# Setup operations of a linear-attention block: spread over the tiles of its first stage, and normalized x written where it is kept

### Which function is being tuned?

```python
xn = _layernorm(x, norm_scale, norm_bias)          # x: (2, 2048, 512)
q = xn @ Wq + bq
k = xn @ Wk + bk
v = xn @ Wv + bv
k = jnp.where(mask, -jnp.inf, k);  v = jnp.where(mask, 0.0, v)
# 16 heads of 32 columns
q = jax.nn.softmax(q, axis=-1)                     # over the columns of a head
k = jax.nn.softmax(k, axis=2)                      # over the rows of the sequence
attn = jnp.einsum('bhse,bhsd->bhed', k, v)
y = jnp.einsum('bhtd,bhed->bhte', q, attn)
emb_out = jax.nn.silu(emb) @ film_emb_W + film_emb_b
scale, shift = jnp.split(emb_out, 2, axis=-1)
h = _layernorm(y, film_norm_scale, film_norm_bias) * (1.0 + scale[:, None, :]) + shift[:, None, :]
return x + jax.nn.silu(h) @ film_out_W + film_out_b
```

### Which lines change?

- The normalization writes straight to `z32`, the transposes read it there, and ScalarE's copy (`z_keep`) and its semaphore go. Waits that stood before that copy now stand on VectorE.
- The row for k is now made by four matmuls of raw Wk against `nb` spread over rows (`nb_broadcast` on ScalarE, four operations of 128x128), put before the second transpose; before, ScalarE multiplied, VectorE summed, and one matmul followed. The row for q is made as before. The row for v and the other vectors' transpose move from tile 3 to tile 7.
- Scaling Wv, the high and low parts of Wo and the sums for v are put one operation to a tile into tiles 2 to 11 of ScalarE's and GpSimd's streams. The embedding's load moves to ScalarE's queue and its Silu to the start of ScalarE's stream; its split moves from VectorE to GpSimd; so does the masked copy of the v row.
- TensorE runs 11 matmuls of the identity (128x128), whose result is not read, before the first transpose of x. Its loop and ScalarE's and GpSimd's over the tiles of stage 1 are written out (TensorE's in both batches, the others in the first).
- The transposes of the embedding's product and the five VectorE operations on it move from before the attention matrix to after `attend(0, 0)` and `y_out(0, 0)`.

```diff
@@ sync: loads of x
-                    sp.wait_ge(t_done, n0 + i - 1)
-                    sp.wait_ge(z_kept, n0 + i - 1)
+                    sp.wait_ge(z_ready, n0 + i - 1)
                     load_x(b, i, u)
@@ gpsimd
+            def split_emb():
+                pool.wait_ge(emb_ready, B)
...
+            def cv_masked():
+                pool.wait_ge(cv_s, 2)
+                g.tensor_tensor(cvm[:, :, :],
...
                 if b == 0:
                     rstd_x(0, 0)
                     rstd_x(1, 1)
+                    split_emb()
                     rstd_x(2, 0)
-                    nb_sum(1, "q")
+                    for c in range(1, C):
+                        nb_sum(0, nbW_q, c)
                     rstd_x(3, 1)
                     q_shift(0, 0)
-                    nb_sum(2, "v", range(1, 2))
...
-                for i in range(2, last):
+                for i in range(2, 4 if b else TILES - 4):
                     rstd_x(i + 2, i % 2)
-                    if b == 0 and i == 2:
-                        nb_sum(2, "v", range(2, C))
-                    if b == 0 and 3 <= i < 5:
-                        w_low_parts("o", 2 * C, (i - 3) * C // 2)
                     q_norm(i - 1, 1 - i % 2)
                     q_shift(i, i % 2)
+                    if b == 0 and 3 <= i <= 5:
+                        nb_sum(1, nbW_v, i - 2)
+                    if b == 0 and i == 7:
+                        cv_masked()
+                    if b == 0 and 8 <= i <= 11:
+                        wo_low_part(i - 8)
@@ scalar
+            act.dma_start(emb_s[:, :, :], emb.rearrange("b (p c) -> p b c", c=EC)).then_inc(emb_in, 16)
             act.wait_ge(consts, 1)
             a.activation(eps_c[:, :], ones[:, 0:1], ACT.Copy, scale=LN_EPS).then_inc(pow_s, 1)
+            act.wait_ge(emb_in, 16)
+            for batch in range(B):
+                a.activation(emb_g[:, :, batch], emb_s[:, batch, :], ACT.Silu).then_inc(emb_ready, 1)
+            def nb_broadcast():
+                act.wait_ge(vec_ready, 1)
+                for c in range(C):
+                    a.activation(nb_rows[:, c, :], ones[:, :], ACT.Copy, scale=nb_c[:, c:c + 1]).then_inc(nb_rows_s, 1)
...
                 if b == 0:
+                    nb_broadcast()
                     zT_high(0, 0)
                     high_parts("k")
-                    z_keep(0, 0)
                     zT_high(1, 1)
-                    z_keep(1, 1)
                     high_parts("q")
-                    nb_times("k")
-                    nb_times("q")
-                    z_keep(2, 0)
+                    for c in range(C):
+                        nb_times("q", nbW_q, c)
                     zT_high(2, 0)
-                    nb_times("v")
...
-                    z_keep(i + 2, u)
...
+                for i in range(2, 6 if b else TILES - 4):
+                    p1_step(i, i % 2)
                     if b == 0 and i == 2:
+                        nb_times("v", nbW_v, 0)
+                        nb_times("v", nbW_v, 1)
+                    if b == 0 and 3 <= i <= 4:
+                        nb_times("v", nbW_v, i - 1)
+                    if b == 0 and 4 <= i <= 7:
+                        scale_v(i - 4)
+                    if b == 0 and 7 <= i <= 10:
+                        wo_high_part(i - 7)
@@ vector
-                v.tensor_scalar(z_at(b, i, u), z_at(b, i, u), mv[:, slot, 0:1], rstd[:, slot:slot + 1],
+                v.tensor_scalar(z32[:, i, :], x_at(b, i, u), mv[:, slot, 0:1], rstd[:, slot:slot + 1],
                                 ALU.subtract, ALU.mult).then_inc(z_ready, 1)
...
-                    for c in range(1, C):
-                        dve.wait_ge(nbW_s, c + 1)
...
-                        v.tensor_tensor(nbW["k"][:, 0, :], nbW["k"][:, 0, :], nbW["k"][:, c, :],
-                                        ALU.add).then_inc(nbsum_s, 1)
@@ tensor
+            def bias_rows_k(bank):
+                pe.wait_ge(nb_rows_s, C)
+                for c in range(C):
+                    pe.wait_ge(w_in["k"][c], 16)
+                    last = nc.tensor.matmul(PS[:, bank, :], nb_rows[:, c, :], w_raw["k"][:, c, :], start=c == 0,
+                                            stop=c == C - 1)
+                last.then_inc(cps_done, 1)
...
+            def warm(n):
+                for _ in range(n):
+                    nc.tensor.matmul(PS[:, 1, 0:P], ident[:, :], ident[:, :], start=True, stop=True)
...
             pe.wait_ge(ident_s, 2)
+            warm(5)
             pe.wait_ge(vec01_in, 32)
             nc.tensor.transpose(PS[:, 7, 0:2 * C], vec_rows, ident[0:2 * C, 0:2 * C]).then_inc(vecT, 1)
+            warm(6)
             transpose_z(0, 0, 0)
...
                 if b == 0:
+                    bias_rows_k(6)
                     transpose_z(0, 1, 1)
...
-                    bias_rows(0, "k", 6)
                     transpose_z(0, 2, 0)
                     project_q(1, 1)
-                    bias_rows(1, "q", 7)
+                    bias_rows_q(7)
...
                 def p1_step(i, u):
+                    if b == 0 and i == 8:
+                        pe.wait_ge(cv_s, 2)
                     transpose_z(b, i + 1, 1 - u)
                     project_k(i, u)
+                    if b == 0 and i == 7:
+                        vectors_and_cv(5)
                     transpose_e(i - 2, u)
                     project_q(i, u)
...
-                with pe.Fori(2, TILES // 2 - 2) as pair:
-                    for u in range(2):
-                        p1_step(pair * 2 + u, u)
+                for i in range(4, TILES - 4):
+                    p1_step(i, i % 2)
...
                 attend(0, 0)
+                if b == 0:
+                    for c in range(2 * C):
+                        last = nc.tensor.transpose(PS[:, 5, c * 2 * B:(c + 1) * 2 * B],
...
```

More of the change, by code:

```diff
@@ L116, in cond_block @@
         bkq_b = {"k": z32[:, 8, :], "q": z32[:, 9, :]}
-        nbW = {"k": z32[:, 4:8, :], "q": eq[:, 4:8, :], "v": k32[:, 4:8, :]}
+        nb_rows = z32[:, 4, :].rearrange("p (c t) -> p c t", c=C)
+        nbW_q = [eq[:, 4 + c, :] for c in range(C)]
+        nbW_v = [z32[:, tile, :] for tile in (15, 14, 10, 11)]
         vec_rows = z32[0:2 * C, 12, 0:P]
@@ L143, in cond_block @@
         vec01_in, qsum_s, en_ready = sem("vec01_in"), sem("qsum_s"), sem("softmax_q")
-        vecT, vec_ready, nbW_s, nbsum_s, cps_done, ckq_s, cv_s = (
-            sem(n) for n in ("vecT", "vec_ready", "nb_times_w", "nb_sum", "c_ps_done", "ckq_s", "cv_s"))
+        vecT, vec_ready, nb_rows_s, nbW_s, nbsum_s, cps_done, ckq_s, cv_s = (
+            sem(n) for n in ("vecT", "vec_ready", "nb_rows_s", "nb_times_w", "nb_sum", "c_ps_done", "ckq_s", "cv_s"))
         next_in = [sem("next_x_in_0"), sem("next_x_in_1")]
@@ L148, in cond_block @@
             sem(n) for n in ("mneg_s", "emb_ready", "film_row", "filmT", "film_ready"))
-        mv_ready, ve_s, rstd_ready, z_ready, z_kept, te_kept = (
-            sem(n) for n in ("mv_ready", "ve_s", "rstd_ready", "z_ready", "z_kept", "te_kept"))
+        mv_ready, ve_s, rstd_ready, z_ready, te_kept = (
+            sem(n) for n in ("mv_ready", "ve_s", "rstd_ready", "z_ready", "te_kept"))
         t_done, zTh_ready, zTl_ready = sem("t_done"), sem("zTh_ready"), sem("zTl_ready")
@@ L218, in x_arrived, with x_at @@
             eng.wait_ge(x_in[u], 16 * (b * LOADS + p4 * TILES // 2 + 1) + 8 * (i - u))
-        def z_at(b, i, u):
+        def x_at(b, i, u):
             return z32[:, i, :] if b and isinstance(i, int) and i < 2 else xs[:, u, :]
@@ L281, in _ @@
                 for i in range(2):
-                    sp.wait_ge(t_done, n0 + TILES)
-                    sp.wait_ge(z_kept, n0 + TILES)
+                    sp.wait_ge(z_ready, n0 + TILES)
                     load_x(b, i, i)
@@ L335, in _, with wo_low_part, nb_sum @@
                             base=DH - 1, pattern=[[DH, HB], [0, DH]], channel_multiplier=-1).then_inc(head_s, 1)
[L338 to L348, removed]
+            def wo_low_part(c):
+                pool.wait_ge(w_high, 2 * C + c + 1)
+                g.tensor_tensor(Wl["o"][:, c, :], w_raw["o"][:, c, :], Wh["o"][:, c, :].bitcast(F32),
+                                ALU.subtract).then_inc(wo_low, 1)
+            def nb_sum(n, parts, c):
+                pool.wait_ge(nbW_s, n * C + c + 1)
+                pool.wait_ge(nbsum_s, n * (C - 1) + c - 1)
+                g.tensor_tensor(parts[0], parts[0], parts[c], ALU.add).then_inc(nbsum_s, 1)
+            def split_emb():
+                pool.wait_ge(emb_ready, B)
+                g.memset(emb_wide[:, :, :, :], 0.0).then_inc(emb_s1, 1)
+                g.tensor_copy(emb_hl[:, :, 0, :], emb_g[:, :, :]).then_inc(emb_s1, 1)
+                pool.wait_ge(emb_s1, 2)
+                g.tensor_tensor(emb_hl[:, :, 1, :], emb_g[:, :, :], emb_hl[:, :, 0, :].bitcast(F32),
+                                ALU.subtract).then_inc(emb_s1, 1)
```

(200 more changed lines are left out.)

29 lines of the change are left out of this document (removed).

### What did one profiled run look like?

The page is one execution under the profiler, slowest core; times in us unless marked ns, Lnnn a source line. Parts: engine busy times, 40 slices in busy tenths (PEclk is TensorE's granted clock), DMA queues, the critical chain, the costliest instruction groups (busy, mean ns, idle before and its releaser), DMA issues. The chain is left out here.

```text
span 481.2 us, 7587 instructions
## 1 busy us (share of the span) xinstructions
PE 456.6 (95%) x2334; PEld 373.5 (78%) x2334; DVE 342.0 (71%) x604; ACT 233.6 (49%) x455; POOL 276.8 (58%) x320
## 2 busy tenths in 40 slices
PE   4988999999999997999999999999999999899996
PEld 2766788878777776888888878888788888788884
DVE  5779988886799845655665888888778762665553
ACT  5874333333677734555542333333265651745552
POOL 2466544441799611977783344444368980588772
PEclk9998999999999999999999999999999999999999
DMA  8801011100222410343441121111100000043333
GB/s 245 282 24 44 22 44 44 44 23 0 89 88 66 154 45 0 110 132 132 132 139 59 44 65 29 36 44 46 44 1 1 0 1 1 22 148 124 126 129 110
DMA packets 19398, 34.76 MB, mean 72 GB/s; under 512 B 2572, under 2 KB 2600, under 8 KB 19368
## 3 DMA queue, kind: packets, MB, share of 16 engines
q1 hardware_dynamic: 19352, 34.38, 22.2%
q10 hardware_dynamic: 16, 0.00, 0.0%
HBM read 25.99 MB, written 8.39 MB: 71 GB/s over the span
## 5 line engine op out<-in xcount | busy, mean ns | idle before, releaser
L673 ACT ACTIVATE z<-PS,filmB,filmA 128x128 f32<-128x128 f32 x128 | 48.9, 458 | 49.8 <-PE PS L1109 49.8
L367 POOL TENSOR_TENSOR exp_q<-exp_q,rq 128x512 f32<-128x512 f32 x26 | 27.3, 1051 | 65.9 <-DVE rq L758 65.9
L406 POOL TENSOR_TENSOR z_low<-z,z_high 128x512 fp32r<-128x512 f32 x32 | 45.7, 1432 | 27.5 <-ACT z_high L589 27.5
L1103 PE MATMUL PS<-Wo_high,ek_high 128*128 128x512 f32 x128 | 53.4, 417 | 1.6 <-DVE ek_low L1048 0.9
L510 ACT ACTIVATE exp_q<-eq 128x512 f32<-128x512 f32 (+1 forms) x32 | 20.2, 633 | 70.0 <-PE PS L1109 49.0
L1103 PE MATMUL PS<-Wk_high,zT_high 128*128 128x512 f32 x120 | 50.8, 423 | 0.1
L1103 PE MATMUL PS<-ek_high,z_high 128*128 128x512 f32 x128 | 50.8, 397 | 0.0
L1105 PE MATMUL PS<-Wo_high,ek_low 128*128 128x512 f32 x128 | 50.4, 393 | 0.0
L1040 DVE TENSOR_TENSOR z<-PS,z 128x512 f32<-128x512 f32 x32 | 22.1, 691 | 39.4 <-PE PS L1105 39.0
L1104 PE MATMUL PS<-Wo_low,ek_high 128*128 128x512 f32 x128 | 50.0, 391 | 0.0
L1105 PE MATMUL PS<-ek_high,z_low 128*128 128x512 f32 x128 | 50.0, 390 | 0.0
(11 more groups left out here) (152 smaller groups left out, 1084.9 us busy)
## 6 DMA issues: line engine op xcount, KB each, us to landing
xs<-in_x SPq DMA_DIRECT2D x62, 256.0 KB, 2.7
out<-z SPq DMA_DIRECT2D x32, 256.0 KB, 2.1
z<-in_L_cond_film_emb_W SPq DMA_DIRECT2D x16, 256.0 KB, 2.7
k<-in_L_cond_Wk SPq DMA_DIRECT2D x4, 256.0 KB, 5.6
k<-in_L_cond_Wq SPq DMA_DIRECT2D x4, 256.0 KB, 6.8
eq<-in_L_cond_Wv SPq DMA_DIRECT2D x1, 1024.0 KB, 7.4
eq<-in_L_cond_film_out_W SPq DMA_DIRECT2D x1, 1024.0 KB, 7.8
z<-in_x SPq DMA_DIRECT2D x2, 256.0 KB, 2.9
```

The source lines that it names most:

```text
L367: g.tensor_tensor(heads(es[:, :]), heads(es[:, :]), per_head(rq[:, u, :]), ALU.mult).then_inc(en_ready, 1)
L406: g.tensor_tensor(z_l[:, i % RING, :], z32[:, i, :], z_h[:, i % RING, :].bitcast(F32), ALU.subtract).then_inc(zl_ready, 1)
L673: a.activation(s32[:, u, cols], PS[:, T_BANK[u], cols], ACT.Silu, bias=filmB[:, c, b:b + 1], scale=filmA[:, c, b:b + 1]).then_inc(silu_rea ...
L1103: nc.tensor.matmul(out_ps, lh, rh, start=start, stop=False)
```

### What were the times without the change?

| what | value |
|---|---|
| time, median of 3 | 482.76 us (482.69 to 482.9) |
| span of the profiled execution | 481.2 us |
| TensorE matmul busy (PE) | 456.6 us, 95% |
| TensorE weight load busy (PEld) | 373.5 us, 78% |
| VectorE busy (DVE) | 342.0 us, 71% |
| GpSimd busy (POOL) | 276.8 us, 58% |
| ScalarE busy (ACT) | 233.6 us, 49% |
| PE idle, 0 to 60 us | 11.9 us |
| PE idle, 60 to 100 us | 0 us |
| PE idle, 180 to 200 us (end of stage 2 and stage 3, first batch) | 3.0 us |

### What happened to the run time?

Run time went up by 0.53%.

The changed kernel took 485.51 us (median of 8 runs, 484.34 to 487.36) against 482.83 us before on the same chips: a ratio of 1.0053, 95% interval 1.004 to 1.0065. The forecast was 477.3 us.

The account below looks back on a forecast made before the run. The prediction took TensorE to bound the kernel, its matmuls busy 95% of the span. With the start summing to 0, it counted 482.8 - 5.2 (middle) - 0.3 (embedding's transposes) = 477.3 us, range 474.8 to 480.2.

Parts of the forecast that it names:

- The failed step: Batch 1's tiles: setup leaves VectorE, the rest goes behind a tile's work, so later tiles run without idle time; 5.2 us.
- the term for the middle: From 30 to 60 us: of 6.5 us lost to TensorE's idle time and slow clock, 5.2 come back.
- The start: Ahead of and in the first projection: 3 us net added, less 1.2 in idle time and 1.8 from faster matmuls, sum 0.
- The embedding's transposes: Moving them frees the path to the attention matrix but lands before the first norm of y; 0.3 us gained.
- The slower case that was named: Four matmuls doubled (4 us more), delayed norm of y costs 1, VectorE gives back only 3: 484.8 us; slower had chance 0.06.

### Why was the prediction wrong?

The main cause of the measured outcome: in seven tiles of batch 1's first stage (3 to 5 and 8 to 11) the change put a setup operation of 1.3 us into GpSimd's stream behind the shift of q, and with it ahead of the inverse root of the next tile, for which VectorE's normalization, and behind it TensorE's transposes, wait. From its evacuation of k to the next tile's, a tile with it took 7.1 to 7.2 us (8.2 the last), against 5.8 to 6.6 us in tiles 4 to 12 of the kernel before. With these operations moved to where GpSimd is idle, behind the root and the normalization, a masked copy moved behind the last tile, and no operation taken from any engine, the kernel took 479.3 us. That is 6.4 us less by the ratios of both kernels to the one before, and 0.8% faster than that one. With only the last four moved it took 480.8 us: those four tiles fell to 6.0 to 6.5 us, and the first three stayed at 7.1.

- **The failed step** was "the change takes that setup from VectorE and puts the rest behind the work of a tile", from which it was read that "the later tiles run without idle time once no setup is left". By it the term for the middle was 5.2 us gained; stage 1 of the first batch ended 3.7 us behind instead. The end of a tile in GpSimd's program is no free time: what stands there comes ahead of the next root. In the changed kernel the statistics lay ready at 85.8 us and the root began at 87.6, behind the shift and the low part of Wo, while GpSimd rested 2.8 us later in the same tile. VectorE's waits for the root grew from 14.8 to 26.2 us, and were 17.9 us with the operations moved. That GpSimd had spare time in a tile was right; where in the tile it lay was not asked. The forecast had even named GpSimd's long setup operations as a part of the old loss, and did not ask what they would do in their new place.
- **A second cost was not foreseen:** VectorE waits for the last low part of Wo before tile 12, though nothing needs it before q of that tile is written. The step from tile 11 to tile 12 took 8.18 us, and in the 15 us from 100 us on TensorE's granted clock read 0.89. With the wait alone moved to where it is needed, the step took 7.08 us, the clock read 1.00 and the kernel took 484.3 us: about 1 us of the loss, which the noise nearly covers, and not the main error.
- **The 5.2 us in the middle: the cause was real, that the number came out at tile 4 is partly luck, and the gain was given back.** The forecast took the 5.2 us from TensorE's idle time and slow clock between 30 and 60 us. The idle time there fell only from 4.8 to 3.7 us, and the clock rose from 0.83 to 1.00, which the forecast had put at 1.7 us: 2.8 us in all. Yet at tile 4 the changed kernel was 5.2 us ahead (k's evacuation at 47.11 against 52.34 us). Of this lead 0.5 us was there at tile 1, and 1.2 us of TensorE's work for the row of v had only moved from tile 3 to tile 7. Setup did leave VectorE: the embedding's split had held it from 46.1 to 49.1 us. From tile 4 to tile 15 the kernel lost 8.9 us.
- **The start: nearly even, as forecast.** TensorE's first projection began 2.1 us later (11.62 against 9.57 us), as the four matmuls for k's row took 3.6 us, but its matmuls ran at 0.39 to 0.47 us from the first, where most of the first nine had taken 0.63 before. It ended 0.4 us later, so the pace saved 1.7 us where 1.8 was counted, and the matmul left out behind it gives 0.9 back. k's first evacuation came 1.5 us earlier; the traces point to three sums of 2.25 us that VectorE no longer makes. At tile 1 the lead was 0.5 us. That the dummy matmuls are what brought the pace is argued from the traces; no run had them left out.
- **The embedding's transposes:** 0.3 us forecast. The lag behind the kernel before fell from 3.85 us, where VectorE masks the rows of reciprocals, to 3.11 at the attention matrix, 0.7 gained, and was back at 3.60 us by the second norm of y: 0.2 us in all in batch 1.
- **The slower case that was named** was another one: a doubled time of the four matmuls and VectorE as the pace. The four matmuls took 3.6 us, not 8, and VectorE was not the pace from tile 4 on: it was idle up to 1.9 us a tile ahead of the normalization.

Even with the seven operations moved the kernel took 479.3 us, not 477.3: the forecast's total gain of 5.5 us came out as 3.8 us (0.0079 of 483). Where the other 1.7 us are is not shown.

### What carries over to other kernels?

Work that moves to an engine with idle time must be put into that idle time: in a stream that runs in order, what is put at the end of a tile delays the first operation of the next, and where another engine waits for that one, the whole ring of engines slows by it, though no engine is full. Read from the timeline what comes next on the engine, who waits for it and where its gap lies, before counting its spare share. When a wait moves to another engine, put it directly ahead of the operation that needs it.

### What did the runs show of the hardware?

VectorE's normalization (128x512, read from SBUF and written to SBUF) takes 0.55 us alone and took 1.39 us when a GpSimd operation of two inputs began 0.18 us ahead of it. The operation held until the normalization was done cost VectorE nearly nothing: the evacuation of k beside it took 0.75 us, against 0.74 to 0.75 alone, and the maximum over k's rows 0.75, against 0.68. Holding it was worth 2.3 us over seven tiles. A gap on the engine's stream is worth most where its neighbour is not in such an operation.
